# Softmax attention: three bfloat16 parts to two float32r parts, score pairs in row tiles, and the values' products moved between a step's score pairs

## The chip, the cores and the metric

One Trainium2 chip, all 8 of its cores. Each core computes the rows of its own block of 512 positions, and all cores run the same program. The time is the device time of one launch in microseconds, that of the slowest core. Three runs of the kernel before gave 1971.3, 1971.94 and 1968.09 us, median 1971.3 us.

## The reference, cut to what matters

The model has four layers in a row over 4096 positions of 256 features: a Taylor-feature attention, an FP4 feed-forward layer, a state-space layer, and last a softmax attention with a mixture of experts. The change touches the last of these only. The attention of that layer, per head (16 heads of 16 features), is plain softmax attention over all 4096 keys:

```
q = (LN(x) @ Wq + bq) / 4 ;  k = LN(x) @ Wk + bk ;  v = LN(x) @ Wv + bv
s[i, j] = q[i] . k[j]                      i: 512 own positions, j: 4096 keys
p[i, j] = exp(s[i, j] - max_j s[i, j])
out[i]  = sum_j p[i, j] v[j] / sum_j p[i, j]
```

Both products need more accuracy than one bfloat16 or one float32r product has. So q and k are kept as a sum of parts, and the parts are stacked along the contraction dimension.

## The kernel before, in words

**Projection** (`project_keys_values`). It goes block by block, 512 positions each: eight blocks of keys and values, then a ninth with the core's own queries. TensorE transposes the normalized input (L1803), multiplies it with the weights in float32r halves (L98 to L100), and ScalarE evicts each key product twice: as float32 (`rest`, L1781) and rounded to bfloat16 (`parts`, L1783). VectorE subtracts (L1691) and rounds the second part (L1692), GpSimd subtracts for the third part (L1666), and SyncE writes the three parts to DRAM (L1654). VectorE also does the rest of the inputs (L1717), the values (L1698), the selection of the core's own block (L1710, L1712) and its normalization (L1683). When all is written, ScalarE's queue loads the first head's keys (L1790).

**Attention** (`softmax_attention`). Six products of parts are kept (`QSLOT`, `KSLOT`), so a head's stacked keys have 96 rows, plus 3 rows of ones on which the negated row maxima sit in three parts: 99 rows x 4096 keys. SyncE loads heads ahead (`load`, L1902 and L1904, four slots), and writes the three rows of maxima into the queries' stack (`maxima`, L1910).

The work of a head is 8 steps of 512 keys, so there are 128 steps `t`. In each step TensorE makes

- four score products, in two pairs: `scores(t, 0)` and `scores(t, 1)` (L2030), keys stationary, queries moving, a bank each of the four-bank tile `sc`; ScalarE takes the exponential of a pair at a time (L1943, 128x1024);
- four value products `values(t - 1)` (L2040), of the step before, in plain float32 and in four column tiles of 32, summed in `acc` over the head;
- four products for the maxima of a later head (L2008), 11 steps ahead (`LEAD`), each in one of three one-bank slots of `ring`, from which VectorE reduces 128x512 (L1953).

The order on TensorE is written out in `steps` and `spread`: two maxima, `scores(t, 0)`, a third, `scores(t, 1)`, the rest, and last `values(t - 1)`. A slot of `ring` is reused after three items, and only VectorE's reading frees it; the two pairs of `sc` have banks of their own, freed by the exponential of the step before. Once per head VectorE finishes the maxima (`nm`, L1957), TensorE turns them (L2013), VectorE splits them (L1964 to L1967), VectorE copies `acc` out (`leave`, L1979), TensorE folds the copy back by tiles of 128 positions (L2017), and VectorE divides (L1971, L1973). The turn and the fold use slots of `ring` too. Ahead of step 0 stand the 32 maxima of head 0, its turn, and the first 12 maxima of head 1 (`first`). The last 11 steps have no maxima.

## Time and profile before

| what | value |
|---|---|
| median of 3 runs | 1971.3 us |
| the profiled execution's own time | 1970.97 us |
| its span on the slowest core (core 1) | 1969.2 us |
| spans of the 8 cores | 1958.9 to 1969.2 us |
| projection and the way to the first maxima, from about | 1398 to 1480 us |
| first maxima, up to the first score pair | 1479.9 to 1509.6 us |
| steps 0 to 116 | 1509.6 to 1872.6 us |
| steps 117 to 127 and the last fold | 1872.6 to 1900.2 us |
| output projection, experts, last norm | 1900.2 to 1969.2 us |

The stages follow each other in time; the borders between blocks of code are barriers, so that a stage's saving or cost passes on to the stages after it. A time in the middle of the trace is counted from the span's start. DVE is VectorE, ACT is ScalarE, POOL is GpSimd, PE is TensorE's matmul and PEld its weight load.

### The profile page before, as it was taken

To read this page: it belongs to the slowest core of one execution; us is meant where nothing else is said; L and a number is where in the kernel's file an instruction comes from. 1 tells how busy PE (TensorE), PEld (TensorE's weight loads), DVE (VectorE), ACT (ScalarE), POOL (GpSimd) and SP (SyncE) were. 2 spreads that over 40 slices of the span, in tenths; PEclk is the share of its full clock that TensorE was granted. 3 is DMA by queue.
4 is the path that set the end of the run, shared out by engine and by line. 5 is a ranking of instruction groups with operands and counts; after the bars stand their busy time and mean duration, and the time that the engine had idled before them with its cause. 6 is when DMAs were issued, how large, how long until landed. Compare 5 with 4: busy or idle time off the path is not lost. (4 is left out here: it accounts for less than half of the span.)

```text
span 1969.2 us, 51939 instructions; the slowest of 8 cores (1958.9 to 1969.2 us)
## 1 busy us (share of the span) xinstructions
PE 1741.4 (88%) x22300; PEld 1249.3 (63%) x22300; DVE 1603.4 (81%) x2879; ACT 881.4 (45%) x1386; POOL 436.1 (22%) x375
## 2 busy tenths in 40 slices
PE   6999999999999998678787799997668999999977
PEld 4777788878787787568777777776651333333323
DVE  6988888888887876799999757777778888888826
ACT  5444444444444442322222265552542666666651
POOL 2000000000000000487878524542332000000000
PEclk9999999999999999798999999998785999999988
DMA  4000000000000000300000000000145222112000
GB/s 142 3 3 14 16 13 15 14 14 13 13 6 3 3 3 3 92 1 1 1 1 1 11 9 1 1 1 0 41 120 118 37 37 37 37 37 37 1 0 11
DMA packets 34963, 44.90 MB, mean 23 GB/s; under 512 B 6824, under 2 KB 32304, under 8 KB 33200
## 3 DMA queue, kind: packets, MB, share of 16 engines
q1 hardware_dynamic: 34448, 40.75, 8.2%
q8 instruction: 178, 2.92, 0.6%
q10 hardware_dynamic: 288, 0.84, 0.2%
q14 instruction: 49, 0.40, 0.1%
HBM read 31.56 MB, written 9.96 MB: 21 GB/s over the span
## 5 line engine op out<-in xcount | busy, mean ns | idle before, releaser
L1953 DVE TENSOR_REDUCE soft_pm<-soft_ring 128x1 f32<-128x512 f32 x512 | 318.0, 680 | 40.7 <-PE soft_ring L2008 40.3
L1943 ACT ACTIVATE soft_pk<-soft_sc 128x1024 f32<-128x1024 f32 x256 | 248.3, 1021 | 169.0 <-PE soft_sc L2030 168.9
L535 ACT ACTIVATE tay_pk<-tay_sc 128x1024 f32<-128x1024 f32 x64 | 65.7, 1027 | 270.5 <-PE tay_ob L107 268.8
L2008 PE MATMUL soft_ring<-soft_k,soft_q 96*128 96x512 bf16 x384 | 137.8, 395 | 4.1 <-DVE soft_pm L1953 3.9
L2040 PE MATMUL soft_acc<-soft_pk,x_V 128*32 128x512 f32 x1024 | 137.2, 608 | 0.4 <-ACT soft_pk L1943 0.4
L527 ACT ACTIVATE tay_qaT<-tay_ring 128x512 f32<-128x512 f32 x128 | 74.8, 601 | 103.4 <-PE tay_ring L610 103.4
L2030 PE MATMUL soft_sc<-soft_q,soft_k 99*128 99x512 bf16 x384 | 113.6, 379 | 0.3
L98 PE MATMUL ffn_y<-f_wdT_high,ffn_hqT_high 128*128 128x256 f32 x192 | 67.5, 351 | 47.6 <-DVE ffn_hqT_rest L1025 47.0
L743 POOL TENSOR_TENSOR tay_piece<-tay_piece,tay_inv 128x256 f32<-128x256 f32 (+1 forms) x18 | 11.0, 610 | 418.3 <-DVE tay_inv L739 418.3
L353 DVE TENSOR_TENSOR tay_qbT_own_rest<-tay_qbT,tay_qbT_own_high 32x512 fp32r<-32x512 f32 x128 | 87.4, 683 | 17.4 <-ACT tay_qbT_own_high L514 16.0
L2008 PEld LDWEIGHTS soft_ring<-soft_k,soft_q 96*128 96x128 bf16 x384 | 32.9, 100 | 100.2 <-DVE soft_pm L1953 70.9
L107 PE MATMUL tay_jn<-tay_vt,tay_ka 128*32 128x65 f32 x3968 | 79.3, 221 | 16.7 <-DVE tay_S L428 6.8
L2187 POOL MEMSET moe_before<- 128x64 f32 x1 | 0.2, 156 | 417.6 <-POOLq L2074 417.6
L107 PEld LDWEIGHTS tay_jn<-tay_vt,tay_ka 128*32 128x32 f32 x3968 | 66.5, 110 | 34.2 <-issue 24.7
L1095 ACT ACTIVATE ffn_hqT_high<-ffn_h 128x512 fp32r<-128x512 f32 x32 | 19.1, 598 | 143.1 <-PE ffn_h L1147 143.1
L610 PE MATMUL tay_ring<-all_ident,tay_qa 128*128 128x128 f32 x512 | 81.2, 281 | 1.0 <-DVE tay_qa L388 0.4
L1582 POOL TENSOR_TENSOR ssm_yT_rest<-ssm_y,ssm_yT_high 128x512 fp32r<-128x512 f32 x32 | 51.9, 1646 | 131.9 <-ACT ssm_yT_high L1418 131.9
L107 PE MATMUL tay_ob<-tay_S,tay_qaT 128*32 128x65 f32 x3968 | 71.0, 220 | 10.1 <-issue 10.1
L98 PEld LDWEIGHTS ffn_y<-f_wdT_high,ffn_hqT_high 128*128 128x128 f32 x192 | 42.0, 219 | 59.3 <-DVE ffn_hqT_rest L1025 53.5
L395 DVE SCALAR_TENSOR_TENSOR tay_pk<-tay_pk,tay_mask 128x1024 f32<-128x1024 f32 x64 | 77.8, 1216 | 0.0
L98 PE MATMUL tay_ring<-tay_wo_high,tay_yT_high 128*128 128x256 f32 x256 | 74.8, 292 | 1.5 <-DVE tay_yT_rest L366 1.5
L514 ACT ACTIVATE tay_qbT_own_high<-tay_ring 32x512 fp32r<-32x512 f32 x128 | 74.9, 586 | 2.4
(467 smaller groups left out, 5230.3 us busy)
## 6 DMA issues: line engine op xcount, KB each, us to landing
soft_k<-k SPq DMA_DIRECT2D x72, 128.0 KB, 3.7
k<-pj_parts SPq DMA_DIRECT2D x16, 384.0 KB, 3.4
x_X<-in_x SPq DMA_DIRECT2D x3, 1024.0 KB, 16.6
quantized<-tay_piece SPq DMA_DIRECT2D x18, 128.0 KB, 1.9
ffn_quant<-quantized SPq DMA_DIRECT2D x6, 384.0 KB, 7.4
x_k<-k SPq DMA_DIRECT2D x18, 128.0 KB, 3.6
x_we<-in_We SPq DMA_DIRECT2D x2, 1024.0 KB
soft_q<-q SPq DMA_DIRECT2D x93, 16.0 KB, 3.4
```

Source lines behind the costliest of these rows:

```text
L98: pe.matmul(out, a_high, b_high, start=start, stop=False)
L107: last = pe.matmul(out[c:c + Q], lhsT[:, c:c + Q], rhs, start=start, stop=stop, skip_group_check=True)
L353: last = dve.tensor_tensor(qbT_own.rest[r, :, i, :], qbT[n % 2][r, :, :], qbT_own.high[r, :, i, :].bitcast(F32), ALU.subtract)
L395: dve.scalar_tensor_tensor(p, p, 1.0, mask[:, :].unsqueeze(1).to_broadcast([P, HALF, P]), ALU.add, ALU.mult).then_inc(masked, 1)
L514: act.activation(qbT_own.high[r, :, i, :], new[r, :, :], ACT.Copy).then_inc(q_part if i < G - 1 else q_moved, 1)
L527: act.activation(qaT[n % 2][:, part * G:part * G + G, :], ring[:, BANK["a", n, part], :].rearrange("p (j t) -> p j t", t=P), ACT.Copy).the ...
L610: last = pe.transpose(to[:, j * P:j * P + P], qa[:, part * G + j, :], g.ident[:, :])
L1943: act.activation(pk[:, t % 2, 2 * half:2 * half + 2, :], sc[:, half, :, :], ACT.Exp).then_inc(exp_done, 1)
L1953: dve.tensor_reduce(pm[:, qt, kb:kb + 1], ring[:, bank, :], axis=AX.X, op=ALU.max).then_inc(ring_free, 1)
L2008: pe.matmul(ring[:, bank, :], qst[i][0:KS, qt * P:qt * P + P], kst[i][0:KS, kb * BLK:kb * BLK + BLK], start=True, stop=True).then_inc(ring ...
L2030: last = pe.matmul(sc[:, half, e, :], kst[h % SLOTS][:, kt * P:kt * P + P], qst[h % SLOTS][:, :], start=True, stop=True)
L2040: last = pe.matmul(acc[CG * j:CG * j + CG, :], g.V[:, s * TPB + j, h, :], pk[:, t % 2, j, :], start=s == 0, stop=s == STEPS - 1, skip_grou ...
```

## The change

The parts become float32r, two of them instead of three, so three products are stacked instead of six: 48 rows, and 50 with the rows of maxima. Two such stacks stand in the two halves of the 128 partitions: the lower half holds the first 2048 keys, the upper the last 2048, and both hold the same queries. A score pair and a pair of maxima is then two matmuls in the two row tiles of 64. In the projection one subtraction of VectorE makes the second part; the rounding and GpSimd's subtraction are gone.

In the attention, `sc` and the old `ring` become one `ring` of three two-bank slots, for maxima pairs and score pairs alike, in the order in which they are issued; an item waits for the item three before it in that order. Turns and folds have a bank `aux` of their own. VectorE reduces 128x1024 at a time. `leave` is on ScalarE, behind the exponential of the step's first pair. The rows of ones come by DMA. `values(t - 1)` is issued behind `scores(t, 0)`, ahead of the step's second maxima pair. The fold is done in column tiles. The core of the diff:

```diff
-NP = 3
-QSLOT = (0, 0, 1, 1, 0, 2)
-KSLOT = (0, 1, 0, 1, 2, 0)
+NP = 2
+QSLOT = (0, 0, 1)
+KSLOT = (0, 1, 0)
 KS = len(QSLOT) * F
+ROW_TILES = 2
+HALF_ROWS = P // ROW_TILES
+HALF_T = T // ROW_TILES
...
-                for b in range(NB + 1):
-                    for m in range(KD):
-                        pool.wait_ge(second_ready, b * KD + m + 1)
-                        pool.tensor_tensor(parts[b % PARTS][:, m, 2, :], rest[b % 2][:, m, :],
-                                           parts[b % PARTS][:, m, 1, :], ALU.subtract).then_inc(parts_ready, 1)
...
-                        c.done(dve.tensor_tensor(r[:, m, :], r[:, m, :], p[:, m, 0, :], ALU.subtract))
-                        dve.tensor_copy(p[:, m, 1, :], r[:, m, :]).then_inc(second_ready, 1)
+                        dve.tensor_tensor(p[:, m, 1, :], r[:, m, :], p[:, m, 0, :].bitcast(F32), ALU.subtract
+                                          ).then_inc(parts_ready, 1)
...
+    PAIRS = NB // ROW_TILES
+    MAXIMA = TPB * PAIRS
     LEAD = 11
+    STEP_ORDER = []
+    for t in range(H * STEPS):
+        m = maxima[t]
+        STEP_ORDER.append(m[0:1] + [("sc", t, 0)] + m[1:2] + [("sc", t, 1)] + m[2:] + small[t])
+    ORDER = first + [item for items in STEP_ORDER for item in items]
+    RING = [item for item in ORDER if item[0] in ("max", "sc")]
+    SLOT = {item: r % 3 for r, item in enumerate(RING)}
+    BEFORE = {item: RING[r - 3] for r, item in enumerate(RING) if r >= 3}
...
-        sc = st.ps("sc", [P, 2, 2, BLK])
-        ring = st.ps("ring", [P, 3, BLK])
+        ring = st.ps("ring", [P, 3, ROW_TILES, BLK])
         acc = st.ps("acc", [P, BLK])
+        aux = st.ps("aux", [P, BLK])
...
+                def leave(h):
+                    act.wait_ge(pv_done, (h + 1) * STEPS)
+                    if h >= 2:
+                        act.wait_ge(fold_ready, h - 1)
+                    act.activation(ub[h % 2][:, :], acc[:, :], ACT.Copy).then_inc(u_ready, 1)
...
+                    if half == 0 and t > STEPS and t % STEPS == 1:
+                        leave(t // STEPS - 1)
...
+                    dve.tensor_reduce(pm[h % 2][:, qt, kb:kb + 1], ring[:, SLOT["max", h, qt, kb], :, :], axis=AX.XY,
+                                      op=ALU.max).then_inc(max_done, 1)
...
+                def slot(item):
+                    if item in BEFORE:
+                        kind, *where = BEFORE[item]
+                        if kind == "max":
+                            pe.wait_ge(max_done, NTH_MAX[BEFORE[item]] + 1)
+                        else:
+                            pe.wait_ge(exp_done, 2 * where[0] + where[1] + 1)
+                    return ring[:, SLOT[item], :, :]
...
+                    for r, rows in enumerate(ROWS):
+                        last = pe.matmul(to[:, r, :], qst[i][rows, qt * P:qt * P + P],
+                                         kst[i][rows, kb * BLK:kb * BLK + BLK], start=True, stop=True)
...
+                    for r, rows in enumerate(ALL_ROWS):
+                        last = pe.matmul(to[:, r, :], kst[h % SLOTS][rows, key:key + P], qst[h % SLOTS][rows, :],
+                                         start=True, stop=True)
...
                 def values(t):
                     if s == 0 and h > 0:
                         pe.wait_ge(u_ready, h)
                     pe.wait_ge(exp_done, 2 * t + 2)
...
+                for t, items in enumerate(STEP_ORDER):
+                    for kind, *where in items:
+                        DO[kind](*where)
+                        if t and kind == "sc" and where[1] == 0:
+                            values(t - 1)
                 values(H * STEPS - 1)
+                fold_tiles(H - 1)
```

On SyncE's queue a head's load stays at 12 DMAs (the keys' of 128 KB each, the queries' of 32 KB instead of 16), a head's rows of maxima take 4 DMAs instead of 3, and 8 DMAs for the rows of ones stand between the load of head 1 and that of head 2, ahead of the experts' weights and of head 0's rows of maxima. A write of parts in the projection carries 512 KB instead of 384.

## Rows read from the trace of the kernel before

**Rows 1.** The page: busy time, share of the span and instructions of each engine.
```profile
PE 1741.4 (88%) x22300; PEld 1249.3 (63%) x22300; DVE 1603.4 (81%) x2879; ACT 881.4 (45%) x1386; POOL 436.1 (22%) x375
```

**Rows 2.** Windows: length; busy PE, PEld, DVE, ACT, POOL; granted clock; DMA share, GB/s.
```profile
1398.00:1470.00 72.00, 60.50 (x367) 53.69 (x366) 62.17 (x108) 45.91 (x76) 23.76 (x18) 0.90 0.29 97
...
1480.00:1490.00 10.00, 10.00 (x18) 1.77 (x18) 9.43 (x16) 0.00 (x0) 9.83 (x4) 0.50 0.67 127
...
1528.00:1870.00 342.00, 332.59 (x1903) 108.79 (x1902) 304.29 (x555) 215.17 (x222) 0.00 (x0) 1.00 0.17 32
```

**Rows 3.** Timeline of a steady step: start, length, engine, line, operation, tiles.
```profile
1655.39 0.38 PE L2008 MATMUL soft_ring<-soft_k,soft_q 96*128 96x512 bf16 x1
1655.70 0.16 PEld L2040 LDWEIGHTS soft_acc<-soft_pk,x_V 128*32 128x32 f32 x8 [0.42 <-issue]
...
1656.70 0.60 PE L2008 MATMUL soft_ring<-soft_k,soft_q 96*128 96x512 bf16 x2
...
1657.13 2.48 DVE L1953 TENSOR_REDUCE soft_pm<-soft_ring 128x1 f32<-128x512 f32 x4 [0.35 <-PE soft_ring L2008]
...
1657.78 1.94 ACT L1943 ACTIVATE soft_pk<-soft_sc 128x1024 f32<-128x1024 f32 x2 [0.90 <-PE soft_sc L2030]
...
1658.54 0.16 PEld L2040 LDWEIGHTS soft_acc<-soft_pk,x_V 128*32 128x32 f32 x8 [0.42 <-issue]
```

**Rows 4.** Timeline of TensorE: steps 0, 1, 117 and the last values' products.
```profile
1509.56 1.03 PE L2030 MATMUL soft_sc<-soft_q,x_k 99*128 99x512 bf16 x2 [0.59 <-DMA soft_q<-soft_m]
...
1515.65 1.94 PE L2040 MATMUL soft_acc<-soft_pk,x_V 128*32 128x512 f32 x8
1517.51 0.13 PEld L2008 LDWEIGHTS soft_ring<-soft_k,soft_q 96*128 96x128 bf16 x2 [1.66 <-issue]
...
1872.55 1.03 PE L2030 MATMUL soft_sc<-soft_q,soft_k 99*128 99x512 bf16 x4
...
1896.69 1.07 PE L2040 MATMUL soft_acc<-soft_pk,x_V 128*32 128x512 f32 x8 [0.36 <-ACT soft_pk L1943]
```

**Rows 5.** Timeline of VectorE in the projection: one block.
```profile
1440.48 1.27 DVE L1712 SCALAR_TENSOR_TENSOR x_Xq<-x_X,x_hot,x_Xq 128x1024 f32<-128x1024 f32 x1
...
1441.94 1.21 DVE L1717 TENSOR_TENSOR pj_xnT_rest<-pj_t,pj_xnT_high 128x1024 fp32r<-128x1024 f32 x1
1443.07 0.67 DVE L1691 TENSOR_TENSOR pj_rest<-pj_rest,pj_parts 128x512 f32<-128x512 f32 x1
...
1444.84 1.28 DVE L1692 CAST pj_parts<-pj_rest 128x512 bf16<-128x512 f32 x1
...
1447.37 1.27 DVE L1712 SCALAR_TENSOR_TENSOR x_Xq<-x_X,x_hot,x_Xq 128x1024 f32<-128x1024 f32 x1
```

**Rows 6.** Timeline of TensorE and GpSimd in the projection.
```profile
1429.62 1.04 PE L1803 MATMUL pj_t<-all_ident,pj_xn 128*128 128x128 f32 x8
...
1430.41 0.48 PE L98 MATMUL pj_k<-pj_xnT_high,pj_wk_high 128*128 128x512 f32 x1
...
1430.72 0.40 PE L99 MATMUL pj_k<-pj_xnT_rest,pj_wk_high 128*128 128x512 f32 x1
...
1430.96 0.40 PE L100 MATMUL pj_k<-pj_xnT_high,pj_wk_rest 128*128 128x512 f32 x1
...
1453.76 1.67 PE L1803 MATMUL pj_t<-all_ident,x_U 128*128 128x128 f32 x8 [3.84 <-DVE x_U L1683]
...
1468.43 1.15 POOL L1666 TENSOR_TENSOR pj_parts<-pj_rest,pj_parts 128x512 bf16<-128x512 f32 x1 [1.09 <-DVE pj_parts L1692]
```

**Rows 7.** Timeline of the first maxima and of SyncE's rows of maxima.
```profile
1480.57 19.22 DVE L1953 TENSOR_REDUCE soft_pm<-soft_ring 128x1 f32<-128x512 f32 x32 [12.22 <-PE soft_ring L2008]
...
1481.32 0.10 PEld L2008 LDWEIGHTS soft_ring<-x_k,soft_q 96*128 96x128 bf16 x1 [0.84 <-DVE soft_pm L1953]
...
1501.76 2.01 SPq L1910 DMA_DIRECT2D soft_q<-soft_m  x3
```

**Rows 8.** The page's groups: ScalarE evicts 128x512; busy us, then mean ns.
```profile
L527 ACT ACTIVATE tay_qaT<-tay_ring 128x512 f32<-128x512 f32 x128 | 74.8, 601 | 103.4 <-PE tay_ring L610 103.4
```

More of the change, by code:

```diff
@@ L1841, in softmax_attention @@
     STEPS = NT // TPB
-    LOADS = 2 * len(QSLOT)
-    MAXIMA = TPB * NB
+    LOADS = 2 * ROW_TILES * len(QSLOT)
+    MASKS = NP * ROW_TILES
+    PAIRS = NB // ROW_TILES
+    MAXIMA = TPB * PAIRS
     LEAD = 11
-    steps = [[] for _ in range(H * STEPS)]
+    ROWS = [slice(r * HALF_ROWS, r * HALF_ROWS + KS) for r in range(ROW_TILES)]
+    ALL_ROWS = [slice(r * HALF_ROWS, r * HALF_ROWS + KA) for r in range(ROW_TILES)]
+    maxima = [[] for _ in range(H * STEPS)]
+    small = [[] for _ in range(H * STEPS)]
     first = []
@@ L1851, in softmax_attention @@
             s = h * STEPS - LEAD + u * STEPS // MAXIMA
-            (first if s < 0 else steps[s]).append(("max", h, u // NB, u % NB))
+            (first if s < 0 else maxima[s]).append(("max", h, u // PAIRS, u % PAIRS))
         s = (h + 1) * STEPS - LEAD
-        (first if s < 0 else steps[s]).insert(0 if s >= 0 else len(first), ("turn", h))
+        (first if s < 0 else small[s]).append(("turn", h))
         if h > 0:
-            steps[h * STEPS + 2].insert(0, ("fold", h - 1))
-    after = [("fold", H - 1)]
+            small[h * STEPS + 2].append(("fold", h - 1))
@@ L1859, in softmax_attention @@
+    AUX = [item for item in ORDER if item[0] in ("turn", "fold")] + [("fold", H - 1)]
+    AUX_BEFORE = {item: AUX[r - 1] for r, item in enumerate(AUX) if r >= 1}
     with Scope(nc, "soft") as st:
-        kst = [g.first_keys] + [st.sb(f"k{i}", [KA, T], BF16) for i in range(1, SLOTS)]
-        qst = [st.sb(f"q{i}", [KA, BLK], BF16) for i in range(SLOTS)]
+        kst = [g.first_keys] + [st.sb(f"k{i}", [P, HALF_T], F32R) for i in range(1, SLOTS)]
+        qst = [st.sb(f"q{i}", [P, BLK], F32R) for i in range(SLOTS)]
@@ L1919, in _ @@
                 for h in range(H):
-                    maxima(h)
+                    mask_rows(h)
                     if h + SLOTS - 1 < H:
@@ L1977, in leave @@
-                def leave(h):
-                    dve.wait_ge(pv_done, (h + 1) * STEPS)
-                    dve.tensor_copy(ub[h % 2][:, :], acc[:, :]).then_inc(u_ready, 1)
-                r = 0
-                for it in first:
-                    item(r, it)
-                    r += 1
-                for s, items in enumerate(steps):
-                    for n, it in enumerate(items):
-                        if n == 1 and s % STEPS == 1 and s > STEPS:
-                            leave(s // STEPS - 1)
-                        item(r, it)
-                        r += 1
-                    if len(items) < 2 and s % STEPS == 1 and s > STEPS:
-                        leave(s // STEPS - 1)
@@ new lines, in turn, with fold_tiles @@
+                def turn(h):
+                    small_bank(("turn", h))
+                    pe.wait_ge(nm_ready, h + 1)
+                    pe.transpose(aux[0:TPB, 0:P], nm[:, :], g.ident[:, :]).then_inc(turned, 1)
+                def fold_tiles(h):
+                    small_bank(("fold", h))
+                    pe.wait_ge(u_ready, h + 1)
+                    for j in range(TPB):
+                        for c in range(0, P, Q):
+                            last = pe.matmul(aux[c:c + Q, j * CG:j * CG + CG], ub[h % 2][:, j * P + c:j * P + c + Q],
+                                             fold[:, :], start=j == 0, stop=True, skip_group_check=True)
+                    last.then_inc(fold_ready, 1)
@@ L2039, in values @@
                     for j in range(TPB):
-                        last = pe.matmul(acc[CG * j:CG * j + CG, :], g.V[:, s * TPB + j, h, :], pk[:, t % 2, j, :],
+                        half, r = divmod(j, ROW_TILES)
+                        tile = 2 * s + half + r * (NT // ROW_TILES)
+                        last = pe.matmul(acc[CG * j:CG * j + CG, :], g.V[:, tile, h, :], pk[:, t % 2, j, :],
                                          start=s == 0, stop=s == STEPS - 1, skip_group_check=True)
                     last.then_inc(pv_done, 1)
-                r = 0
-                for it in first:
-                    item(r, it)
-                    r += 1
+                DO = {"max": maximum, "sc": scores, "turn": turn, "fold": fold_tiles}
+                for kind, *where in first:
+                    DO[kind](*where)
                 pe.wait_ge(const_done, NCONST)
-                for t, items in enumerate(steps):
-                    spread = (items[0:2], items[2:3], items[3:])
-                    for part, work in zip(spread, (lambda: scores(t, 0), lambda: scores(t, 1),
-                                                   lambda: values(t - 1) if t else None)):
-                        for it in part:
-                            item(r, it)
-                            r += 1
-                        work()
+                pe.wait_ge(ones_in, 16 * ROW_TILES * SLOTS)
+                for t, items in enumerate(STEP_ORDER):
+                    for kind, *where in items:
+                        DO[kind](*where)
+                        if t and kind == "sc" and where[1] == 0:
+                            values(t - 1)
                 values(H * STEPS - 1)
-                for it in after:
-                    item(r, it)
-                    r += 1
+                fold_tiles(H - 1)
 def project_output(nc, g):
```

201 lines of the change are left out of this document (95 added, 106 removed).

## The prediction

> **What bounds the kernel now.** I read the page's busy times first: over the whole span TensorE is busy 88% and VectorE 81%, ScalarE 45% [rows 1]. That is an average over six stages, and the change touches two, so the windows by stage come next [rows 2]. In the steady attention (1528 to 1870 us) TensorE is busy 333 of 342 us at the full clock, VectorE 304 and ScalarE 215. In the projection TensorE has 60.5 and VectorE 62.2 of 72 us. During the first maxima VectorE has 9.4 of 10 us and the granted clock is 0.50.
>
> Then the timeline of one step [rows 3]. It repeats every 2.84 us (values' loads at 1655.70 and 1658.54), and the reader should see that nothing in it waits long: eight products at 0.22 us, 0.09 us more between the last of them and the values' products (1655.39 to 1655.70 is 0.31), and 1.00 us from there to the next maxima. 8 x 0.22 + 0.09 + 1.00 = 2.85. So TensorE's own work sets the step; VectorE's four reductions (2.48 us) and ScalarE's two exponentials (1.94 us) fit inside. From the first score pair to that of step 117 it takes 1872.55 - 1509.56 = 363.0 us, and to the last values' products another 24.1 us [rows 4].
>
> **The change, part by part.**
>
> *What gets cheaper on the engines.* Per step VectorE reduces twice 128x1024 instead of four times 128x512. A VectorE operation of 128x1024 takes 1.21 us and the next starts after 1.13 us [rows 5]: 2.26 us. TensorE's eight products become four pairs; if the two of a pair overlap, a step's own work is about 4 x 0.24 + 0.09 + 1.00 = 2.05 us. No engine has more than 2.3 us of work a step then. What decides is the order of the waits.
>
> *The chain through a step.* Items of the ring alternate: first maxima pair, first score pair, second maxima pair, second score pair. Each waits for the item three before it. So the first score pair of step t+1 waits until VectorE has read the second maxima pair of step t. And `values(t)` stands behind that score pair in TensorE's order, and the second maxima pair of step t+1 behind `values(t)`. That is a closed loop, once round per step, with nothing overlapping in it:
>
> - second maxima pair, start to VectorE's start: the first float32r product after a gap takes 0.48 us [rows 6], and VectorE follows 0.04 us after the product it waits for (1656.70 + 0.39 to 1657.13, rows 3): 0.52
> - the reduction 1.21, and from its end to TensorE's next load 0.07 (1480.57 + 0.68 to 1481.32) [rows 7]: 1.28
> - the score pair to the values' products: 0.31 from the first to the second start of float32r products after a gap [rows 6], plus the 0.09 of the switch [rows 3]: 0.40
> - the values' products to the next maxima [rows 3]: 1.00
>
> Sum 3.20 us against 2.84. The other waits of the loop are met in time: the second score pair starts 0.31 after the maxima pair, its exponential ends 0.31 + 0.52 + 1.02 + 0.07 = 1.92 us after it, before `values(t)` at 0.52 + 1.28 + 0.40 = 2.20. VectorE's other reduction lies in the idle part. Over the 117 steps up to step 117: 117 x 3.20 = 374.4 us.
>
> *How far the two products of a pair overlap* no row shows. From below: four column tiles' loads stand eight in 0.16 us [rows 3], so tiles start some 7 ns apart, nothing on this scale. From above: no overlap, a product 0.24 us behind the other [rows 6], which counts twice in the loop (before VectorE, before the values): 117 x 0.48 = +56 us. I take the column tiles' row, the nearest in kind. The Trainium skill, "TensorE: Matmul & The Clock Gate", Part 3, The mechanism, says that a weight load overlaps products in flight only where the row groups differ, which is so here. The same page, LDWEIGHTS, prices a load of 128 columns at 128 / 1.2 GHz = 0.107 us; with the two loads one after the other the sum would be about 117 x 0.21 = 25 us more.
>
> *The copy of the sums on ScalarE.* `leave` follows the exponential of the first pair of the head's second step, and `values` of the new head waits for it, right behind that same score pair. Instead of 0.40 us behind the pair it starts after 0.52 to the exponential, 0.92 to the next instruction (1.94 for two, 1.02 for one) [rows 3], 0.60 for the copy [rows 8] and 0.07: 2.11. That is 1.71 us for each of the 14 heads that end before step 117: +23.9 us. Before, VectorE did it beside the products.
>
> *Turn and fold* move to `aux`. On TensorE they fall into its wait for the reduction (over 1 us of each 3.20), on VectorE into its 0.9 us of idle time: nothing. Were that cover gone they would cost what they take, under 1 us a head.
>
> *The low clock at the start.* Before, the first values' products took 1.86 us (1515.65 to 1517.51) instead of 1.00 [rows 4]. A step at the low clock has 0.86 us more there, and some 0.5 us more for the two pairs in the loop: 1.4 us. I give it three or four such steps, +5 us, from 0 to 15. So steps 0 to 116: 374.4 + 23.9 + 5 = 403 against 363, **+40 us**.
>
> *The last 11 steps.* Without maxima the loop is `values(t-1)`, second score pair, its exponential, `values(t)`: 1.00 + 0.52 + 1.02 + 0.07 = 2.61 us. 11 x 2.61 + 0.40, and 1.4 us for a copy behind an exponential, is 30.5 us against 24.1 [rows 4]: **+6.5 us**.
>
> *The clock at the copies.* Round each copy TensorE idles 1 us and then 1.7 us with one score pair between. In the projection a wait of 3.84 us was followed by a lowered clock: eight transposes took 1.67 us instead of 1.04 [rows 6]. Some copies may do the same, and a step at the low clock then costs 1.4 us: seven such steps, **+10 us**, from 0 to 40.
>
> *The projection.* VectorE's block takes 1447.37 - 1440.48 = 6.89 us, and the roundings go (1.28 us the longer [rows 5]). TensorE's own block is 0.8 for the transposes [rows 6], 12 x 0.23 and 24 products of half the columns at 0.12: 6.4 us, so it takes over: -0.45 us for five blocks. The wait of 3.84 us for the own block's normalization [rows 6] comes from VectorE's lag and shrinks to a few tenths: -3.5. At the end go a rounding and GpSimd's 1.15 us [rows 6]: -1.6. Writes a third larger give back about 1. Together **-6 us**, from -10 to 0.
>
> *The start.* 16 reductions at 1.13 instead of 32 in 19.22 [rows 7] save 1 us, the shorter split half of one. But the rows of maxima queue on SyncE behind eight more DMAs, and are four instead of three, up to 0.67 us each [rows 7]. Their landing released step 0 (1509.56, [rows 4]). I take **+2.5 us**, from 0 to 6; hidden if the transfers already queued set that landing.
>
> Sum: -6 + 2.5 + 40 + 6.5 + 10 = +53 us. The profiled execution took 1970.97 us (span 1969.2), 0.3 under the median of 1971.3, so the sum goes on either: **2024 us**.
>
> **The rivals.**
>
> *Pairs that don't overlap.* The loop becomes 3.68 us: 56 us more, 2080 us. For it: no row shows two row tiles at once. Against it: the column tiles' loads.
>
> *The clock stays low for long.* In the first maxima one product per 0.6 us left it at 0.50 throughout [rows 2, 7], and the new loop has over 1 us of idle time in each step. Against it: with the values' products in each step it rose, and stayed at 1.00 for the 342 us of the steady stage [rows 2]. Half the steps low is 60 x 1.4 = 84 us less the 15 counted: about 2093 us; all of them about 2170.
>
> *Faster: VectorE becomes the bound.* If the loop doesn't bind, because TensorE's wait for the reduction isn't on the way to the values, a step costs VectorE's 2.26 us plus its work per head, some 1.35 us in 8 steps: 2.43. 117 x 2.43 = 284 against 363, and with the other terms (copies and low clock off) about 1971 - 79 - 6 + 2.5 + 6.5 = 1895 us. The point from which the change gains is a loop of 2.84 us. For it: each engine's work is smaller. Against it: the order above. The Trainium skill, "TensorEngine Tiling (Array Packing)", PSUM Bottleneck, says that tiling speeds up TensorE and that emptying PSUM may then be the limit; by it the 2.26 us of VectorE would rule, and that is this rival.
>
> *No net change*, the loop at 2.85 us: the reduction of two banks would have to take 0.9 us.
>
> **How the numbers follow.** Forecast 0.62 (its own range 1998 to 2060, from the bounds of start, clock and loads), no overlap 0.15, low clock 0.12, VectorE the bound 0.08, no change 0.03. The predicted time is that of the first. The range of 8 in 10 takes in the second case and the lower part of the third: 1990 to 2095. Under 0.2% (4 us) can't be told from no change here. Faster 0.08, same 0.03, slower 0.89.
>
> **What the profile after would show.** Right: in a steady step the values' products 3.2 us apart; TensorE's load of the first score pair waiting about 1 us for VectorE's reduction; VectorE and ScalarE each idle a quarter or more of the stage; once in 8 steps a step of 4.9 us, with the values waiting for ScalarE's copy; the steps without maxima 2.6 us apart; two score products of a pair starting within 0.02 us. Wrong: pair members 0.1 or 0.24 us apart (longer), a granted clock of 0.5 within the steps (longer), VectorE busy nine tenths and steps under 2.84 us (shorter). The likeliest miss is a size in the loop, since 0.1 us there is 12 us of the time.

## The result, and the profile after

The kernel after takes 2077.8 us (median of 4 executions) against 1971.6 us (4): a ratio of 1.0537, 95% interval 1.0497 to 1.0578, slower by 106 us. The forecast was 2024 us, 53 us more. The range (1990 to 2095) holds the time and the direction is right; the size is off by a factor of two. The comparisons here use only executions that no disturbance of a whole die lengthened.

The page of the kernel after (its slowest core, core 5): first row the busy time that answers to [rows 1], then the costliest groups with busy us, mean ns and the idle time ahead of them.

```profile
PE 1753.6 (84%) x22684; PEld 1279.4 (62%) x22684; DVE 1558.3 (75%) x2557; ACT 904.4 (43%) x1402; POOL 399.9 (19%) x354
...
L1980 DVE TENSOR_REDUCE soft_pm<-soft_ring 128x1 f32<-128x1024 f32 x256 | 304.3, 1219 | 172.5 <-PE soft_ring L2034 172.3
...
L2070 PE MATMUL soft_acc<-soft_pk,x_V 128*32 128x512 f32 x1024 | 165.3, 723 | 33.3 <-ACT soft_u L1963 24.8
...
L2044 PE MATMUL soft_ring<-soft_q,soft_k 50*128 50x512 f32 x384 | 94.8, 498 | 54.8 <-DVE soft_pm L1980 54.8
```

Every engine's share fell while the time grew: no engine is the bound, each waits for another. In these rows VectorE stands idle 172.5 us ahead of its maxima, waiting for TensorE; TensorE waits 54.8 us for VectorE's maxima ahead of the score pairs and 24.8 us for ScalarE's copy ahead of the values.

Below, core 1 is compared with core 1, the core of the rows of before. Its windows (columns as in [rows 2]): the steady attention, then three short stretches round the copy of one head.

```profile
1528.00:1930.00 402.00, 309.95 (x2151) 106.72 (x2147) 265.86 (x281) 226.49 (x230) 0.00 (x0) 0.87 0.19 30
...
1653.00:1659.00 6.00, 3.55 (x26) 1.14 (x26) 3.40 (x3) 3.56 (x4) 0.00 (x0) 1.00 0.96 149
1659.00:1670.00 11.00, 10.52 (x74) 3.69 (x70) 5.81 (x7) 4.36 (x5) 0.00 (x0) 0.53 0.06 8
1670.00:1680.00 10.00, 7.71 (x51) 2.62 (x49) 7.94 (x10) 6.58 (x7) 0.00 (x0) 1.00 0.00 0
```

In [rows 2] the granted clock of the steady stage was 1.00; here it is 0.87. The short stretches show how: a copy's step at 1.00 with TensorE busy 3.55 of 6 us, then 11 us at about half the clock (1.2 instead of 2.4 GHz), then 1.00 again.

The timeline of two steps, one with a copy and one steady, answers to [rows 3].

```profile
1598.08 1.06 PE L2070 MATMUL soft_acc<-soft_pk,x_V 128*32 128x512 f32 x8
...
1600.89 0.19 PEld L2044 LDWEIGHTS soft_ring<-soft_q,soft_k 50*128 50x128 f32 x2 [1.29 <-DVE soft_pm L1980]
...
1601.43 1.02 ACT L1969 ACTIVATE soft_pk<-soft_ring 128x1024 f32<-128x1024 f32 x1 [0.56 <-PE soft_ring L2044]
...
1602.36 0.59 ACT L1963 ACTIVATE soft_u<-soft_acc 128x512 f32<-128x512 f32 x1
1603.00 0.16 PEld L2070 LDWEIGHTS soft_acc<-soft_pk,x_V 128*32 128x32 f32 x8 [1.92 <-ACT soft_u L1963]
...
1604.00 0.50 PE L2034 MATMUL soft_ring<-x_k,soft_q 48*128 48x512 f32 x2
1604.10 0.19 PEld L2044 LDWEIGHTS soft_ring<-soft_q,soft_k 50*128 50x128 f32 x2
1604.33 0.39 PE L2044 MATMUL soft_ring<-soft_q,soft_k 50*128 50x512 f32 x2
...
1604.54 2.36 DVE L1980 TENSOR_REDUCE soft_pm<-soft_ring 128x1 f32<-128x1024 f32 x2 [2.57 <-PE soft_ring L2034]
...
1605.81 0.19 PEld L2044 LDWEIGHTS soft_ring<-soft_q,soft_k 50*128 50x128 f32 x2 [1.29 <-DVE soft_pm L1980]
...
1606.24 0.16 PEld L2070 LDWEIGHTS soft_acc<-soft_pk,x_V 128*32 128x32 f32 x8 [0.24 <-issue]
...
1607.24 0.50 PE L2034 MATMUL soft_ring<-x_k,soft_q 48*128 48x512 f32 x2
```

The steady loop can be read off: maxima pair to VectorE 0.54 (1604.00 to 1604.54), through the reduction to TensorE's next load 1.27 (1605.81), to the values 0.43, through them 1.00 (1607.24). That is 3.24 us from values to values (1603.00 to 1606.24). The copy's step runs from the values before, at 1598.08, to 1603.00: 4.92 us. The 1.92 ahead of its values' loads is counted from the last load on; the matmuls themselves stood idle 1.61 us there.

The same core's TensorE round the next copy but one (matmuls only):

```profile
1656.21 0.50 PE L2044 MATMUL soft_ring<-soft_q,soft_k 50*128 50x512 f32 x2 [0.84 <-DVE soft_pm L1980]
1658.32 1.06 PE L2070 MATMUL soft_acc<-soft_pk,x_V 128*32 128x512 f32 x8 [1.61 <-ACT soft_u L1963]
...
1661.86 1.93 PE L2070 MATMUL soft_acc<-soft_pk,x_V 128*32 128x512 f32 x8
...
1666.61 1.93 PE L2070 MATMUL soft_acc<-soft_pk,x_V 128*32 128x512 f32 x8
...
1671.02 1.06 PE L2070 MATMUL soft_acc<-soft_pk,x_V 128*32 128x512 f32 x8
```

After TensorE idled 0.84 us, ran one pair and idled 1.61 us, the values' products take 1.93 instead of 1.06 us for two steps. The steps from 1658.32 on take 3.54, 4.75 and 4.41 us instead of 3.25: 2.95 us for one such drop. Counted over the 127 periods of core 1, 10 of the 14 copies that end before step 117 are followed by one (10 or 11 on every other core). Eight cost 2.95 us, one lasted three steps longer (7.3 us), one was shorter (1.8): 32.7 us. The first steps had another 4.1, the last eleven 4.5.

Where core 1's 82.6 us (1969.2 to 2051.8) come from, with the borders of [rows 4] and [rows 7]:

| stretch | before | after | change | forecast |
|---|---|---|---|---|
| up to the projection's first product (code untouched) | 1396.5 | 1394.0 | -2.5 | 0 |
| projection, to the first maxima | 83.4 | 75.5 | -7.9 | -6 |
| to the first score pair | 29.6 | 34.0 | +4.4 | +2.5 |
| steps 0 to 116 | 363.0 | 438.6 | +75.6 | +50 |
| steps 117 to 127 | 24.1 | 35.9 | +11.8 | +6.5 |
| the rest | 72.5 | 73.8 | +1.3 | 0 |

The forecast's 50 are its 40 for the steps and its 10 for the clock at the copies. The remaining distance to the 110.6 us between the two profiled executions (1970.97 and 2081.53) is a matter of which core is slowest: core 1 was the longest before and is the shortest after. Over all eight cores the mean span grew by 96.6 us, 90.9 of it from the first score pair to the last values' products (87.4 on core 1). Core 5's first 0.2 ms, whose code is the same in both, ran at a granted clock of 0.81, which made it 16.9 us later than core 5 of before at the feed-forward layer; and its steps held more low clock (156 us, core 1 140).

### The profile page after: what moved, and what is told of

Read it like the earlier page. It is cut to its first block and busy times, and to the rows that moved or that the text cites. A ratio compares the mean times of both kernels' runs of the same rounds, so it can differ in the third digit from the quotient of the medians.

```text
span 2079.8 us, 52402 instructions; the slowest of 8 cores (2051.8 to 2079.8 us)
## 1 busy us (share of the span) xinstructions
PE 1753.6 (84%) x22684; PEld 1279.4 (62%) x22684; DVE 1558.3 (75%) x2557; ACT 904.4 (43%) x1402; POOL 399.9 (19%) x354
## 5 line engine op out<-in xcount | busy, mean ns | idle before, releaser
L1980 DVE TENSOR_REDUCE soft_pm<-soft_ring 128x1 f32<-128x1024 f32 x256 | 304.3, 1219 | 172.5 <-PE soft_ring L2034 172.3
L1969 ACT ACTIVATE soft_pk<-soft_ring 128x1024 f32<-128x1024 f32 x256 | 261.2, 1025 | 247.1 <-PE soft_ring L2044 247.1
L2070 PE MATMUL soft_acc<-soft_pk,x_V 128*32 128x512 f32 x1024 | 165.3, 723 | 33.3 <-ACT soft_u L1963 24.8
L2044 PE MATMUL soft_ring<-soft_q,soft_k 50*128 50x512 f32 x384 | 94.8, 498 | 54.8 <-DVE soft_pm L1980 54.8
L2034 PEld LDWEIGHTS soft_ring<-soft_k,soft_q 48*128 48x128 f32 x384 | 42.5, 219 | 106.2 <-issue 60.5
L2034 PE MATMUL soft_ring<-soft_k,soft_q 48*128 48x512 f32 x384 | 104.1, 541 | 1.8 <-DVE soft_pm L1980 1.6
L2044 PEld LDWEIGHTS soft_ring<-soft_q,soft_k 50*128 50x128 f32 x384 | 40.6, 212 | 104.0 <-DVE soft_pm L1980 90.2
L356 DVE TENSOR_TENSOR tay_qbT_own_rest<-tay_qbT,tay_qbT_own_high 32x512 fp32r<-32x512 f32 x128 | 87.4, 683 | 18.8 <-ACT tay_qbT_own_high L517 17.5
```

The source lines that it names most:

```text
L356: last = dve.tensor_tensor(qbT_own.rest[r, :, i, :], qbT[n % 2][r, :, :], qbT_own.high[r, :, i, :].bitcast(F32), ALU.subtract)
L1969: act.activation(pk[:, t % 2, 2 * half:2 * half + 2, :], ring[:, SLOT["sc", t, half], :, :], ACT.Exp).then_inc(exp_done, 1)
L1980: dve.tensor_reduce(pm[h % 2][:, qt, kb:kb + 1], ring[:, SLOT["max", h, qt, kb], :, :], axis=AX.XY, op=ALU.max).then_inc(max_done, 1)
L2034: last = pe.matmul(to[:, r, :], qst[i][rows, qt * P:qt * P + P], kst[i][rows, kb * BLK:kb * BLK + BLK], start=True, stop=True)
L2044: last = pe.matmul(to[:, r, :], kst[h % SLOTS][rows, key:key + P], qst[h % SLOTS][rows, :], start=True, stop=True)
L2070: last = pe.matmul(acc[CG * j:CG * j + CG, :], g.V[:, tile, h, :], pk[:, t % 2, j, :], start=s == 0, stop=s == STEPS - 1, skip_group_check ...
```

## The experiments

Each kernel ran beside the kernel before; ratios are to that. The letters of the theories are those of the expectations.

**1. The copy on VectorE again.** From the kernel after, `leave` is a VectorE copy at the start of the head's second step:

```diff
-                    act.activation(ub[h % 2][:, :], acc[:, :], ACT.Copy).then_inc(u_ready, 1)
...
-                    if half == 0 and t > STEPS and t % STEPS == 1:
-                        leave(t // STEPS - 1)
...
+                    dve.tensor_copy(ub[h % 2][:, :], acc[:, :]).then_inc(u_ready, 1)
...
+                    if t > STEPS and t % STEPS == 1:
+                        leave(t // STEPS - 1)
```

> The changed kernel with one edit: VectorE, not ScalarE, copies the sums out, at the start of the head's second step, so the values no longer wait behind an exponential. Theory A (a loop of 3.24 us through maxima, reduction, score pair and values, plus copies that idle TensorE and thereby lower its clock): the step after a copy falls from 4.92 to about 3.4 us, 15 x 1.5 = 23 us, and with the idle time the low clock after copies goes too, some 30 us more: about 2025 us, low clock only in the first steps. Rival B (the idle 1 us of every step lowers the clock, the copies don't): only the 23 us go, about 2055 us, and low stretches stay as they are.

Measured: ratio 1.0124 (1.0080 to 1.0168), 2002.89 us in the profiled execution. Core 1, timeline at a copy and window of the steady stage:

```profile
1801.40 0.68 DVE L1998 COPY soft_u<-soft_acc 128x512 f32<-128x512 f32 x1
...
1802.13 0.16 PEld L2070 LDWEIGHTS soft_acc<-soft_pk,x_V 128*32 128x32 f32 x8 [0.41 <-DVE soft_u L1998]
```
```profile
1528.00:1890.00 362.00, 279.94 (x2238) 98.81 (x2230) 282.22 (x306) 227.01 (x222) 0.00 (x0) 1.00 0.21 34
```

The copy's step is 3.41 us instead of 4.92, the others stay at 3.25, and the clock is 1.00 throughout the window; the low clock of the first steps stays. Steps 0 to 116 fell by 53.7 us (436.7 to 383.0, values to values). Of that 14 x 1.51 = 21.1 is the wait; the other 32.6 is the low clock, the same as the 32.7 counted above. It gained more than either theory said, because both had priced the clock too low.

**2. The wait kept, but filled.** Ahead of the values of a new head TensorE makes seven products of the identity without use, into `aux` (the trace has two records for each float32 product, hence x14), while the copy stays where it is:

```diff
+                        pe.wait_ge(m2_ready, min(h + 1, H))
+                        for _ in range(7):
+                            pe.matmul(aux[:, 0:P], g.ident[:, :], g.ident[:, :], start=True, stop=True)
                         pe.wait_ge(u_ready, h)
```

> The changed kernel with seven products of the identity with itself (about 0.21 us each, result unused) issued while TensorE waits for a copy; the computation is unchanged. Theory A: they fill 1.5 us that was idle, so steps with a copy stay near 4.9 us, and the clock stays at full speed after copies: 30 to 35 us less than the changed kernel, about 2045 us. Rival B (the clock falls for the idle time of ordinary steps): no change, 2078 us, or a little more.

Measured: ratio 1.0238 (1.0188 to 1.0289), 2030.67 us. Core 1, timeline and window:

```profile
1624.93 1.83 PE L2067 MATMUL soft_aux<-all_ident 128*128 128x128 f32 x14
...
1625.96 0.59 ACT L1963 ACTIVATE soft_u<-soft_acc 128x512 f32<-128x512 f32 x1
1626.69 0.16 PEld L2073 LDWEIGHTS soft_acc<-soft_pk,x_V 128*32 128x32 f32 x8
```
```profile
1528.00:1910.00 382.00, 301.93 (x2418) 120.79 (x2418) 272.17 (x289) 232.34 (x235) 0.00 (x0) 1.00 0.19 32
```

Work that computes nothing made the kernel faster. The copy's steps got 0.09 us longer (5.01), yet steps 0 to 116 take 402.1 us instead of 436.7. Of the 34.6 us 2.9 come from the first steps, where the clock rose earlier in this execution, and the longer copies' steps take back 1.2: 32.9 us go with the drops behind the copies. The same wait with TensorE busy in it leaves the clock up: this parts the two costs of the copy, 21 us of waiting and some 33 us of clock.

**3. The values' products last in the step**, behind the second score pair as before, all else as after:

```diff
-                        if t and kind == "sc" and where[1] == 0:
+                        if t and kind == "sc" and where[1] == 1:
                             values(t - 1)
```

> The changed kernel with one edit: the values' products of the last step go back behind the step's second score pair. Theory A: the ring's order makes the same loop there (first maxima pair, its reduction, the second score pair, values), so a steady step stays at 3.2 us; but the copy on ScalarE now has a maxima pair and a wait beside it, so steps with a copy fall from 4.9 to about 3.5 us, and the low clock with them: about 2025 us. Rival C (the place of the values' products between the pairs is what costs): steady steps fall to 2.8 us or less, about 1960 us.

Measured: ratio 1.0125 (1.0068 to 1.0183), 2002.03 us in the profiled execution. Core 1, the values' loads of two steps and what the second score pair waits for:

```profile
1801.98 0.16 PEld L2070 LDWEIGHTS soft_acc<-soft_pk,x_V 128*32 128x32 f32 x8 [0.25 <-issue]
...
1804.80 0.19 PEld L2044 LDWEIGHTS soft_ring<-soft_q,soft_k 50*128 50x128 f32 x2 [1.29 <-DVE soft_pm L1980]
...
1805.24 0.16 PEld L2070 LDWEIGHTS soft_acc<-soft_pk,x_V 128*32 128x32 f32 x8 [0.25 <-issue]
```

The steady step is 3.25 us again, so the theory that moving the values back frees the steps (about 1960 us) falls. The copy is now done before the values need it (3.33), no low clock follows it, and the last 11 steps take 22.3 us instead of 34.6. Two steps a head, those of the turn and of the fold, became 3.51 and 3.54.

**4 and 5. Which wait closes the loop.** To experiment 1 one VectorE operation without use is added per step, ahead of the second maxima reduction (4) or, with the set `SECOND` holding the other item, ahead of the first (5):

```diff
                     dve.wait_ge(max_ready, n + 1)
+                    if ("max", h, qt, kb) in SECOND:
+                        dve.tensor_scalar(junk[n % 2][:, :], junk[n % 2][:, :], 1.0, None, ALU.mult)
                     dve.tensor_reduce(pm[h % 2][:, qt, kb:kb + 1], ...)
```

> The version with the copy on VectorE, plus one VectorE operation without use (128x256, in SBUF) right ahead of the second maxima reduction of each step. Nearest row: a VectorE operation of 128x256 on its own takes 0.40 us, behind another some 0.35. Theory A (the loop of a step runs through the second maxima reduction): the steps become 3.25 + 0.35 = 3.60 us and the time 2002 + 117 x 0.35 = 2043 us. Rival F (VectorE's whole work or both reductions set the step): this one and its partner ahead of the first reduction both reach 2043. Rival G (TensorE's own work sets it): neither moves, 2002.

> The same operation without use, ahead of the first maxima reduction of each step instead; VectorE does the same work in all. Theory A: VectorE has 0.9 us of idle time behind that reduction in each step, so it is hidden: steps of 3.25 us, 2002 us (up to 2007 for heads' ends). Rival F: 2043 as its partner. Rival G: 2002.

Measured: ratios 1.0311 (1.0279 to 1.0343) and 1.0189 (1.0167 to 1.0211), against 1.0124 without the operation. Timelines, first ahead of the second reduction, then ahead of the first:

```profile
1803.90 0.29 DVE L1980 TENSOR_SCALAR soft_junk<-soft_junk 128x256 f32<-128x256 f32 x1 [0.39 <-PE soft_ring L2044]
...
1804.11 1.22 DVE L1981 TENSOR_REDUCE soft_pm<-soft_ring 128x1 f32<-128x1024 f32 x1
```
```profile
1801.02 0.28 DVE L1980 TENSOR_SCALAR soft_junk<-soft_junk 128x256 f32<-128x256 f32 x1
...
1801.22 1.22 DVE L1981 TENSOR_REDUCE soft_pm<-soft_ring 128x1 f32<-128x1024 f32 x1
```

The operation delays the reduction by 0.20 to 0.21 us (0.35 had been expected). Ahead of the second reduction it lengthens every steady step by 0.20 (3.25 to 3.45). Ahead of the first it lengthens none: 3.25. VectorE does the same work in both, so it isn't VectorE's total that sets the step but the wait that runs through the second reduction. The two kernels ran beside the same executions of the kernel before, and their ratios differ by 0.0122, which is 24 us; 117 x 0.20 is 23. By steps alone the fourth kernel should be 117 x 0.20 = 23 us over experiment 1; core 5 is 22.0 us over (2013.1 and 1991.1). Cores 0 and 1 ran 110 and 130 us of their steps at a lowered clock, which makes its ratio larger. The fifth kernel's steps are those of experiment 1, and its cores 0 to 6 end between 1986.6 and 1994.9 us; core 7, which gives the time, had 57 us of lowered clock in its steps. Of its 0.0065 over experiment 1 half lies in the kernel before itself, whose compared executions had a median of 1970.6 us beside this one and 1976.9 beside experiment 1; the rest stays open.

**6. Another order through the same three slots**, from experiment 1: score pair, both maxima pairs, score pair, and the values last.

```diff
-        STEP_ORDER.append(m[0:1] + [("sc", t, 0)] + m[1:2] + [("sc", t, 1)] + m[2:] + small[t])
+        STEP_ORDER.append([("sc", t, 0)] + m[0:2] + [("sc", t, 1)] + m[2:] + small[t])
...
-                        if t and kind == "sc" and where[1] == 0:
+                        if t and kind == "sc" and where[1] == 1:
```

> The version with the copy on VectorE, and another order of a step's items: first score pair, both maxima pairs, second score pair, then the values' products of the step before. Theory A (only the loops of waits through three shared slots set the step): the longest loop is now first score pair, 0.54 to its exponential, 1.08 through it, second score pair, 0.42 to the values, 1.00 for them: 3.04 us instead of 3.25, and the last 11 steps as in the version with the values last. 2002 - 117 x 0.21 - 7 = about 1970 us. Rival F (VectorE sets the step): 2002 less the 7 of the last steps, 1995. Rival H (TensorE idles in one stretch of over 1.2 us per step and the clock falls): above 2002.

Measured: ratio 1.0045 (1.0016 to 1.0073), median 1979.1 us. Core 4, timeline:

```profile
1801.33 0.16 PEld L2070 LDWEIGHTS soft_acc<-soft_pk,x_V 128*32 128x32 f32 x8 [0.24 <-issue]
...
1803.94 0.19 PEld L2044 LDWEIGHTS soft_ring<-soft_q,soft_k 50*128 50x128 f32 x2 [1.08 <-ACT soft_pk L1963]
...
1804.38 0.16 PEld L2070 LDWEIGHTS soft_acc<-soft_pk,x_V 128*32 128x32 f32 x8 [0.25 <-issue]
```

The step is 3.05 us, as worked out from the waits alone, and the wait is now for ScalarE. So the loop is understood well enough to compute another one from its pieces. What had been left out are the steps of a head's turn and fold, 3.25 and 3.34 us, 7 us in all. Neither order through three two-bank slots comes down to the 2.84 us of [rows 3]; experiment 8 takes the slots apart.

**7. The place of the values alone.** The kernel before, with nothing but its values' products between the score pairs:

```diff
-                    for part, work in zip(spread, (lambda: scores(t, 0), lambda: scores(t, 1),
-                                                   lambda: values(t - 1) if t else None)):
+                    for part, work in zip(spread, (lambda: (scores(t, 0), values(t - 1) if t else None),
+                                                   lambda: scores(t, 1), lambda: None)):
```

> The kernel before (bfloat16 parts, own banks for the score pairs), with one part of the change alone: the values' products of the last step issued between a step's two score pairs. Theory A (the shared slots and not the place of the values' products make the new step long): a loop values, third maximum, second score pair, exponential, values is 1.00 + 0.22 + 0.52 + 1.02 + 0.07 = 2.83 us, as long as TensorE's own work, so the steps stay at 2.85 to 2.9; the last 11 steps become 2.61 us (+5.5 us), and the values of a new head wait some 0.5 us for VectorE's copy (+7): 1983 us, from 1976 to 1990. Rival J (the place alone makes a step some 0.3 us longer): 1983 + 35 = about 2018 us.

Measured: ratio 1.0214 (1.0159 to 1.0270), median 2020.4 us: the rival's number, not by its mechanism. The steady step is only 0.10 longer (2.94). The rest comes at the heads' ends, where before had 3.74 and 3.88: here five steps of eight take 3.43, 3.58, 4.00, 3.58 and 4.02. The copy now ends last even on VectorE:

```profile
1834.56 0.68 DVE L1979 COPY soft_u<-soft_acc 128x512 f32<-128x512 f32 x1
...
1835.29 0.16 PEld L2040 LDWEIGHTS soft_acc<-soft_pk,x_V 128*32 128x32 f32 x8 [1.51 <-DVE soft_u L1979]
```

The last 11 steps are 2.72 us each. No low clock followed this wait; it is shorter than that of the kernel after (1.92 at the same load, and 1.61 against 1.02 us between matmuls).

**8. Row tiles and two float32r parts, with own banks for the score pairs.** The score pairs have four banks again and maxima single slots of one bank (products of one row tile each, alternating between the halves), the values stand last and the copy is on VectorE:

```diff
-        ring = st.ps("ring", [P, 3, ROW_TILES, BLK])
+        sc = st.ps("sc", [P, 2, ROW_TILES, BLK])
+        ring = st.ps("ring", [P, 3, BLK])
```

> The float32r parts, row tiles and projection of the changed kernel, but banks and order of the kernel before: score pairs have four banks of their own, maxima are single products in three one-bank slots (neighbours in different row tiles), the values last, the copy on VectorE. Theory A (the shared ring of three two-bank slots is what costs, row tiles are cheap): the loop is gone, a step is set by VectorE's four reductions and TensorE's work, 2.5 to 2.7 us, and the projection keeps its 10 us: 1930 to 1950 us. Rival D (float32r products in row tiles cost more on TensorE than they save): steps of 2.84 us or more, 1965 us or more.

> The version with own banks for the score pairs once more, the same kernel, for its time beside the kernel before in more rounds: 1950 to 1965 us by the profiled execution (1963.5 us, steps of 2.70 us).

The first time gave no interval (1954.9 us the fastest, 1963.5 profiled). The second gave a ratio of 0.9906 (0.9868 to 0.9943): 0.9% faster than before. Core 1 of the first:

```profile
1758.39 0.08 PEld L2024 LDWEIGHTS soft_ring<-all_ident,soft_nm 128*4 128x4 f32 x1 [1.49 <-DVE soft_pm L1963]
...
1800.70 0.19 PEld L2019 LDWEIGHTS soft_ring<-soft_k,soft_q 48*128 48x128 f32 x2 [0.84 <-DVE soft_pm L1963]
...
1801.23 2.48 DVE L1963 TENSOR_REDUCE soft_pm<-soft_ring 128x1 f32<-128x512 f32 x4 [0.22 <-PE soft_ring L2019]
...
1801.98 0.18 PEld L2019 LDWEIGHTS soft_ring<-soft_k,soft_q 48*128 48x128 f32 x1 [0.52 <-DVE soft_pm L1963]
...
1802.41 0.16 PEld L2055 LDWEIGHTS soft_acc<-soft_pk,x_V 128*32 128x32 f32 x8 [0.24 <-issue]
...
1805.11 0.16 PEld L2055 LDWEIGHTS soft_acc<-soft_pk,x_V 128*32 128x32 f32 x8 [0.25 <-issue]
```

Steps of 2.70 us, with VectorE idle only 0.22 of them. These rows show that a loop still sets the step, though a shorter one: the first maximum behind the values to VectorE's start 0.53 (1800.70 to 1801.23), through its reduction to the fourth maximum, which needs its slot, 0.75 (1801.98), to the values 0.43 (1802.41), and 1.00 for them. That is 2.70. The turn was the weak place: its load waits 1.49 us (between matmuls TensorE idles 0.61), its step takes 3.90, and in 5 of 14 heads on core 1 the next ran at the low clock (3.86).

**9. The fourth maximum behind the values, the turn and the fold behind the third.** 

```diff
+    steps = [(m[0:2], m[2:3] + few, m[3:]) for m, few in zip(steps, small)]
```

> The version with own banks for the score pairs, with the fourth maximum of a step behind the values' products and the turn and the fold behind the third maximum. Theory A: there VectorE waited 0.22 us in each step of 2.70 us until the values' products let TensorE fill the ring, and 11 to 14 heads had a low-clock step behind the turn. Now VectorE's four reductions of 0.62 us rule: 2.50 us, 117 x 0.2 = 23 us less than 1955 to 1963, about 1935 us. Rival I (TensorE's own products, not VectorE, make 2.65 us of the 2.70): about 1955.

Measured: ratio 1.0166 (1.0141 to 1.0192). A miss: the steps became 2.94 us, not 2.50. Core 3, timeline, and core 2, window of the first steps:

```profile
1801.00 0.32 PEld L2019 LDWEIGHTS soft_ring<-soft_k,soft_q 48*128 48x128 f32 x3 [0.84 <-DVE soft_pm L1965]
...
1802.28 0.18 PEld L2019 LDWEIGHTS soft_ring<-soft_k,soft_q 48*128 48x128 f32 x1 [0.75 <-DVE soft_pm L1965]
...
1802.95 0.16 PEld L2055 LDWEIGHTS soft_acc<-soft_pk,x_V 128*32 128x32 f32 x8 [0.37 <-issue]
```
```profile
1510.00:1590.00 80.00, 79.62 (x342) 26.81 (x338) 44.62 (x79) 34.52 (x35) 0.00 (x0) 0.51 0.16 26
```

The loop of experiment 8 is still there, and the move made it longer: fourth maximum behind the values, 0.54 to VectorE, 0.74 through the reduction to the third maximum that needs its slot (1801.00 to 1802.28), 0.67 to the values behind the second score pair (1802.95) where experiment 8 had 0.43, 1.00 for them. That is 2.95 us, and VectorE idles 0.46 us a step instead of 0.22. The expectation had taken VectorE's 0.22 us of idle time for the cause; it follows from the loop. The steps alone don't make the 1.0166: on core 3, at the full clock but for 2 us, steps 0 to 116 take 364.5 us, but on core 2, the slowest, 392.1, as its first steps run at the low clock for 83 us. Why the clock rises so late there stays open.

**10. Only the turn later**, from experiment 8: behind the first score pair, two maxima later.

```diff
+    for items in steps:
+        if items and items[0][0] == "turn":
+            items.insert(2, items.pop(0))
```

> The version with own banks for the score pairs, with the turn of the maxima two maxima later in its step. There TensorE waited 1.5 us ahead of the turn, the step took 3.90 us instead of 2.70, and in 5 of 14 heads the next step ran at the low clock (3.86). Theory A (the wait is one for VectorE's last maximum of the head): the step becomes 2.70 + 0.7 for VectorE's extra work = 3.4 us, and the low-clock steps go: 13 x 0.5 + 5 x 1.2 = 12 us less than 1955 to 1963, about 1948 us. Rival: VectorE's queue is the bound there anyway, and only the low-clock steps go: 1955 us.

Measured: ratio 0.9847 (0.9812 to 0.9883), median 1949.0 us: 1.5% faster than before, the best version. Core 1's window:

```profile
1528.00:1838.00 310.00, 296.98 (x2204) 117.57 (x2204) 290.79 (x517) 211.94 (x218) 0.00 (x0) 1.00 0.23 40
```

The turn's step takes 3.30 us instead of 3.90, and the clock is 1.00 over the whole window. The steady step stays at 2.70. Steps 0 to 116 take 331.4 us, values to values, where before took 357.9 and after 436.7.

## Why the prediction was half right

**The step that failed: "The clock at the copies", with "seven such steps, +10 us, from 0 to 40".** It had the place and the mechanism: TensorE idles, runs one score pair, idles again, and some copies are followed by a lowered clock. Its size was wrong twice. A drop isn't one low-clock step of 1.4 us but three lengthened ones, 0.29 + 1.50 + 1.16 = 2.95 us; and 10 copies of 14 caused one, not half of them. That is 32.7 us, and 4.5 more in the last steps, against 10. Experiments 1 and 2 show it from both sides: without the wait 32.6 us of clock go, with the wait filled 32.9. On core 1 this one term accounts for 27 of the 30 us by which the forecast of 53 fell short of 82.6. The other 28 us, up to 110.6, belong to the slowest core (above), for which the prediction had no term.

The mistake in reading was to price a drop from one step's products. The trace of before showed a lowered clock after a wait, with eight transposes at 1.67 us [rows 6]; what the later blocks' products took behind them would have given a drop its length. And half the copies was a guess between bounds.

**The loop** was right in kind and nearly in size: 3.24 us against 3.20 (its pieces 0.54, 1.27, 0.43, 1.00 against 0.52, 1.28, 0.40, 1.00). Experiments 4 and 5 show that it closes through the second reduction, and 6 that its pieces add up in another order. The 0.04 are 5 us over 117 steps.

**Pairs overlap.** Two row tiles' products of 128x512 take 0.50 us after a gap and 0.40 otherwise, and in experiment 8 a single one takes 0.50 and 0.39. The rival without overlap (3.68 us) falls. The Trainium skill, "TensorE: Matmul & The Clock Gate", Part 3, The mechanism, says that a load overlaps products in flight only where the row groups differ. Within a pair the trace agrees: two products with their loads take the 0.50 us of one. Between pairs it goes further than the rule, and the measurement decides: the next pair's two loads, into the same two row tiles, stand at 1604.10, while the pair that started at 1604.00 still runs, and that next pair starts at 1604.33.

**The copy's step** was 4.92 us, worked out as 3.20 + 1.71 = 4.91. **The last steps** were 2.61 to 2.62 us, worked out as 2.61; with 4.02 for the copy and without the low clock they make 31.4 us against 30.5. **The start's low clock** cost 4.1 against 5. **Turn and fold** were free, in `aux`: no step of after but the copy's stands out at full clock.

**The projection** gave -7.9 on core 1, -6.7 as the mean over the cores, for -6: its period is 6.52 us (1426.98 to 1433.50 in the timeline, 6.4 worked out, 6.89 before). **The start** cost +4.4 for +2.5. Step 0 waited for the rows of maxima, as forecast:

```profile
1497.18 2.49 SPq L1925 DMA_DIRECT2D soft_q<-soft_m  x4
...
1503.54 0.80 PE L2044 MATMUL soft_ring<-soft_q,x_k 50*128 50x512 f32 x2 [8.06 <-DMA soft_q<-soft_m]
```

**The rivals.** "VectorE becomes the bound" was at 1895 us; it needs other banks, and even with them (experiment 10) VectorE had 291 of 310 us and the gain was 1.5%. "The clock stays low for long" was described for the steady steps' idle time, and that is refuted: experiment 1 has the same idle time in each step and keeps 1.00. But a part of that rival was true at the copies: 140 of the 471 us of core 1's steps ran at the low clock, and the prediction had only a few steps or half of all.

**The parts of the change.** The time beyond before has three owners, which don't add up simply, as they wait for each other. The copy on ScalarE, right behind the score pair that the values follow, costs 0.0537 - 0.0124 of the time, some 80 us by the ratios and 56 us on core 1 of the two profiles (2051.8 and 1995.6; 66 us as the mean of eight cores), of which more than half is clock on core 1. It costs this only together with the place of the values: experiment 3 leaves the copy where it is, moves the values, and saves as much. The place of the values costs 0.0214 even in the kernel before. The shared ring of three two-bank slots costs 3.25 against 2.70 us a step. The float32r parts in row tiles and the shorter projection are what is worth having, and with own banks it is again a loop through the maxima's three slots, not an engine's work, that sets the 2.70.

## What to carry to other kernels

Price a wait on TensorE twice: the wait itself, and the lengthened steps behind it if the clock falls, whose number and length are read from a drop in the same trace, over all the steps it touches. Where an operation of another engine must end between two steps, put it behind work that doesn't need it, or give TensorE something to do meanwhile. An engine's small idle time doesn't make it the bound: experiment 9 took it so and lost. When buffers are shared by items that different engines free, write out the closed loop of waits and add up its pieces; halving the items while doubling the banks of each can make the step longer though every engine has less to do.

## What the runs showed of the hardware

- In a stage at 1.00 the granted clock fell behind a stretch in which TensorE ran one pair only (0.84 us idle, the pair, 1.61 idle). Steps with one idle stretch of 0.86 us in 3.25 kept it at 1.00. The same place didn't always do so: 4 copies of 14 were followed by none. Nor does the idle time alone decide: experiment 7 idles 1.02 us between matmuls at each copy without a drop, experiment 8 only 0.61 us at the turn, with a drop behind 5 of 14 on core 1.
- How long a drop lasts isn't fixed: three lengthened steps behind most copies of the kernel after, one behind most of those at the turns of experiment 8 (+1.16 us).
- Once low it stayed low although TensorE was busy 10.52 of the 11 us from 1659 to 1670, and in experiment 9, on core 2, 79.62 of the 80 us from 1510 to 1590.
- Besides 0.50 and 1.00 the profiles have stretches at 0.81, on cores in twos or fours, in some executions of a stage and not in others. Core 5 of the kernel after, window of the Taylor stage, and core 0 of experiment 6 in its steps:

```profile
30.00:185.00 155.00, 151.15 (x2837) 127.28 (x2840) 128.48 (x216) 67.88 (x120) 2.86 (x5) 0.81 0.02 4
```
```profile
1528.00:1600.00 72.00, 59.54 (x440) 21.71 (x438) 54.24 (x57) 43.05 (x43) 0.00 (x0) 0.81 0.26 42
```

  With some 100 us of it, cores 0 to 3 of experiment 6 took 369 to 370 us for steps 0 to 116, cores 4 to 7 360 to 363.
- The added VectorE multiplication by a constant, 128x256 float32 in SBUF, takes 0.28 to 0.29 us and the next operation starts 0.20 to 0.21 us behind its start. The expectation had taken the 0.40 us of another operation of 128x256 for it.
